# Two consecutive norms folded into one scaling, and key-group stores issued two groups ahead of their loads

**Profile.** The page is one execution under the profiler, slowest core; times in us unless marked ns, Lnnn a source line. Parts: engine busy times, 40 slices in busy tenths (PEclk is TensorE's granted clock), DMA queues, the critical chain, the costliest instruction groups (busy, mean ns, idle before and its releaser), DMA issues.

```text
span 1277.2 us, 30811 instructions
## 1 busy us (share of the span) xinstructions
PE 1143.4 (90%) x10820; PEld 422.4 (33%) x10820; DVE 1081.8 (85%) x1254; ACT 1014.0 (79%) x1885; POOL 174.0 (14%) x230
## 2 busy tenths in 40 slices
PE   2878889999998999899999989998999998968997
PEld 1445322222222222222222222222222222433776
DVE  8777799999998999899899989998999992035997
ACT  1573678999997999799889989998999999766442
POOL 5445300000000000000000000000000000002886
PEclk9786899999998999899999999999999999979999
DMA  6322201010101010101010101011110241002100
GB/s 172 112 77 67 56 16 42 16 41 16 42 16 43 16 42 16 43 16 43 19 40 18 54 25 34 25 33 28 31 35 23 63 60 38 1 1 91 69 24 17
DMA packets 40437, 51.72 MB, mean 40 GB/s; under 512 B 15499, under 2 KB 29957, under 8 KB 40159
## 3 DMA queue, kind: packets, MB, share of 16 engines
q1 hardware_dynamic: 39335, 49.62, 14.4%
q10 hardware_dynamic: 952, 0.07, 0.1%
HBM read 38.93 MB, written 10.74 MB: 39 GB/s over the span
## 4 chain that ended last, share of the span: by engine, by line
PE 40%; DVE 34%; issue 10%; ACT 7%; SPq 3%; POOL 3%; DMA 2%; ACTq 0%; DVEq 0%; POOLq 0%
DVE space L924 28%; PE AC L1287 17%; PE PS L1274 11%; PE PS L1195 6%; ACT probs L740 4%; POOL probs L582 3%; DVE k_op L1081 2%; DMA k_parts<-space 2%; SPq L328 1%; PE PS L1412 1%; SPq L340 1%; ACT q_exp L709 1%; PE PS L1162 1%; PE PS L1438 1%; SPq L330 1%
## 5 line engine op out<-in xcount | busy, mean ns | idle before, releaser
L740 ACT ACTIVATE probs<-PS 128x512 f32<-128x512 f32 x1600 | 865.4, 595 | 102.3 <-PE PS L1274 71.7
L924 DVE TENSOR_REDUCE space<-PS 128x2 f32<-128x1024 f32 x780 | 861.0, 1174 | 58.7 <-PE PS L1195 57.8
L1287 PE MATMUL AC<-probs,v_head 128*32 128x256 f32 x6400 | 512.2, 394 | 2.4 <-ACT probs L740 0.6
L1274 PE MATMUL PS<-q_exp,k_op 64*128 64x512 bf16 x1600 | 314.3, 389 | 49.6 <-ACT q_exp L709 16.4
L1195 PE MATMUL PS<-k_op,q_max 64*128 64x512 bf16 (+1 forms) x1560 | 294.3, 375 | 12.1 <-DVE space L924 11.8
L1287 PEld LDWEIGHTS AC<-probs,v_head 128*32 128x32 f32 x6400 | 128.3, 108 | 245.6 <-issue 134.4
L1274 PEld LDWEIGHTS PS<-q_exp,k_op 64*128 64x128 bf16 x1600 | 76.8, 92 | 397.0 <-ACT probs L740 348.5
L542 POOL TENSOR_TENSOR mparts<-negmax,zero 128x8 bf16<-128x8 f32 x15 | 3.4, 229 | 725.1 <-DVE negmax L932 725.1
L1195 PEld LDWEIGHTS PS<-k_op,q_max 64*128 64x128 bf16 x1560 | 77.4, 93 | 65.9 <-DVE space L924 29.5
L582 POOL TENSOR_TENSOR probs<-k_op 128x512 f32<-128x512 f32 x64 | 79.7, 1277 | 130.7 <-ACT k_op L781 129.5
L1081 DVE TENSOR_TENSOR k_op<-PS,space 128x1024 f32<-128x1024 f32 x64 | 74.4, 1217 | 12.6 <-PE PS L1426 9.4
(11 more groups left out here) (207 smaller groups left out, 492.1 us busy)
## 6 DMA issues: line engine op xcount, KB each, us to landing
k_op<-k_parts SPq DMA_DIRECT2D x30, 312.0 KB
k_op<-k_parts SPq DMA_DIRECT2D x30, 192.0 KB
k_parts<-space SPq DMA_DIRECT2D x36, 128.0 KB, 2.4
k_op<-k_parts SPq DMA_DIRECT2D x30, 96.0 KB
v_all<-la_parts SPq DMA_DIRECT2D x24, 96.0 KB
space<-lb_parts SPq DMA_DIRECT2D x16, 128.0 KB, 7.2
q_parts<-space SPq DMA_DIRECT2D x7, 256.0 KB, 3.0
q_max<-q_parts SPq DMA_DIRECT2D x32, 56.0 KB
```

What stands on the lines that cost most here:

```text
L740: s.activation(probs[:, j % PR, hf * HALF:(hf + 1) * HALF], ST[:, ring(j, hf) % 3, :], ACT.Exp).then_inc(exp_done, 1)
L924: v.tensor_reduce(blockmax_v[par][:, c, kb, :], MU[:, u % 2 * 2:u % 2 * 2 + 2, 0:w], axis=AX.X, op=ALU.max).then_inc(mx_done, 1)
L1274: p.matmul(ST[:, ring(j, hf) % 3, :], k_op[par][rows, j * 128:(j + 1) * 128], q_exp[par][rows, :], start=True, stop=True).then_inc(st_done, 1)
L1287: ins = p.matmul(AC[32 * q:32 * q + VW, c0:c1], v_head[par][:, j, :], probs[:, j % PR, hf * HALF + c0:hf * HALF + c1], start=(k == 0 and p ...
```

**Old kernel.**

| | us |
|---|---|
| median of 3 runs | 1279.53 |
| lowest, highest | 1278.93, 1280.51 |
| profiled execution: time, span | 1279.3, 1277.2 |

**Task.**

```python
def layernorm(x, eps=1e-05):
    m, v = mean(x), var(x)
    return (x - m) / sqrt(v + eps)

# attention: the input is layernorm(x), and is normed again
xn  = (z - mean(z)) * rsqrt(var(z) + 1e-5) * ln_g + ln_b        # z = layernorm(x)
xfn = (ctx - mean(ctx)) * rsqrt(var(ctx) + 1e-5) * tln_g + tln_b
q, k, v = xn @ q_w + q_b, xfn @ k_w + k_b, xfn @ v_w + v_b      # 16 heads of 8
w = softmax(q k^T / sqrt(8), over the keys)
x = x + w v

# experts: the input is layernorm(x) again, here with an RMS norm behind it
t = z * rsqrt(mean(z * z) + 1e-6) * norm_w                      # z = layernorm(x)
probs = softmax(t @ gate_w.T); two best experts, renormalised
h1, h3 = t @ w1.T + 2 (t @ a1.T) @ b1.T, t @ w3.T + 2 (t @ a3.T) @ b3.T   # per expert
x = x + sum over experts of weight * (silu(h1) * h3 @ w2.T + low-rank part)
```

**Modification.** The second norm of x is no pass of its own any more. The variance of layernorm(x) is v / (v + eps1), so both norms together are (x - mean) / sqrt(v (1 + eps2) + eps1 eps2), up to terms that are smaller still for the second eps; the kernel takes that root on ScalarE, its reciprocal on VectorE, and one step of refinement (r = r (1.5 - 0.5 r r val)) in four small operations. At the end the same form stands for the layer norm with the RMS norm behind it. The transposes there wait for single tiles. In the prologue the order of VectorE's work changes too: the statistics of the first context tiles stand ahead of the scaling of x, and the first normed context group ahead of q. ScalarE issues all its small loads before its first root. SyncE issues the store of group gi+2 right behind the load of group gi, with two semaphores for the stores by turns; the stores of groups 0 and 1 stand ahead of the first load, and the load of q_exp comes later.

```diff
--- before.py
+++ after.py
@@ -236,9 +236,9 @@
         names = ("const_ready masks_ready pool_step x_in w_in qw_in cols_in ctx_in_s ctxl_in ffn_in "
                  "z_ready rows_ready masks0_ready bn_done sd_done xt_ready xn_ready q_ps q_ready q_hi q_mid q_res q_lo "
                  "k_copied cvar_done csd_done cstat_ready cn_ready cn_act_ready ct_ps kn_ready k_ps k_hi k_res k_mid k_lo "
-                 "v_ps v_ready k_stored q_stored lt_ps lt_ready lk_ps lk_ready lv_ps lv_ready lrep_ready "
+                 "v_ps v_ready q_stored lt_ps lt_ready lk_ps lk_ready lv_ps lv_ready lrep_ready "
                  "ls_ps ls_ready prep_ps prep_ready prep_sum masked_ready "
-                 "lz_ready lp_ready lpt_ps lpt_ready y_ps y_sum var1_done sd1_done zt_ready sq_done ms_done sd2_done "
+                 "lz_ready lp_ready lpt_ps lpt_ready y_ps y_sum var1_done sd1_done "
                  "tn_ready tt_ps tt_ready lg_ps lg_sub lg_exp h_ps silu_ready act_ready "
                  "bt_split b_stored b_loaded la_ps la_hi la_mid la_res_done la_ready la_stored base_ps base_ready uv_ready "
                  "down_ps down_used out_ready out_stored").split()
@@ -247,6 +247,7 @@
         y_stored = [sem(f"y_stored{i}") for i in range(2)]
 
         kg_loaded = [sem(f"kg_loaded{i}") for i in range(2)]
+        kg_stored = [sem(f"kg_stored{i}") for i in range(2)]
         y_loaded = sem("y_loaded")
         la_loaded = [sem(f"la_loaded{e}") for e in range(E)]
         q_loaded = sem("q_loaded")
@@ -338,23 +339,25 @@
                 sp.wait_ge(S["k_hi"], gi + 1)
                 for j in range(3):
                     sp.dma_start(k_parts[:, j * DH:(j + 1) * DH, n0:n0 + w],
-                                 k_split[c % 2][:, j, o:o + w]).then_inc(S["k_stored"], 16)
+                                 k_split[c % 2][:, j, o:o + w]).then_inc(kg_stored[gi % 2], 16)
 
             store_k(0)
             sp.wait_ge(S["q_stored"], 7 * 16)
             sp.wait_ge(S["rows_ready"], 1)
             load_q(q_max[0], 0, qm_loaded)
-            load_q(q_exp[0], 0, q_loaded)
+            store_k(1)
 
             for gi in range(NB):
                 n0, w = group(gi)
-                if gi >= 1:
-                    store_k(gi)
-                sp.wait_ge(S["k_stored"], 48 * (gi + 1))
+                sp.wait_ge(kg_stored[gi % 2], 48 * (gi // 2 + 1))
                 if gi >= 2:
                     sp.wait_ge(kg_loaded[gi % 2], 64 * (gi // 2))
                 load_k(0, 0, n0, w, kg_loaded[gi % 2])
+                if gi + 2 < NB:
+                    store_k(gi + 2)
                 if gi == 2:
+                    load_q(q_exp[0], 0, q_loaded)
+                if gi == 4:
                     sp.wait_ge(qm_loaded, 32)
                     sp.wait_ge(S["rows_ready"], 2)
                     load_q(q_max[1], 1, qm_loaded)
@@ -593,16 +596,11 @@
                 act.dma_start(cols[0:w, i:i + 1], v.rearrange("(p a) -> p a", a=1)).then_inc(S["cols_in"], 16)
 
             act.dma_start(qw_sb[:, :], q_w).then_inc(S["qw_in"], 16)
-            load_vector(0)
-            load_vector(1)
-
+            for i in range(6):
+                load_vector(i)
+            act.dma_start(ctx_left[:, :], ctx_in[0, NM:NK, :]).then_inc(S["ctxl_in"], 16)
             act.wait_ge(S["bn_done"], 1)
             s.activation(rx[:, 0, :], mvx[:, :, 1], ACT.Sqrt).then_inc(S["sd_done"], 1)
-            for i in range(2, 6):
-                load_vector(i)
-            act.dma_start(ctx_left[:, :], ctx_in[0, NM:NK, :]).then_inc(S["ctxl_in"], 16)
-            act.wait_ge(S["bn_done"], 2)
-            s.activation(rx[:, 1, :], mvx[:, :, 1], ACT.Sqrt).then_inc(S["sd_done"], 1)
 
             act.wait_ge(S["cols_in"], 6 * 16)
             for hf in range(2):
@@ -645,7 +643,7 @@
                 c, o = gi // 2, (gi % 2) * MB
                 act.wait_ge(S["k_ps"], gi + 1)
                 if gi >= 4:
-                    act.wait_ge(S["k_stored"], 48 * (gi - 3))
+                    act.wait_ge(kg_stored[gi % 2], 48 * (gi // 2 - 1))
                 s.activation(k_split[c % 2][:, 0, o:o + w], SCB[:, 2 + gi % 2, 0:w], ACT.Copy).then_inc(S["k_hi"], 1)
 
                 act.wait_ge(S["q_lo"], 1)
@@ -752,13 +750,6 @@
 
             act.wait_ge(S["var1_done"], 1)
             s.activation(rx[:, 0, :], mvx[:, :, 1], ACT.Sqrt).then_inc(S["sd1_done"], 1)
-            for a in range(TA):
-
-                act.wait_ge(S["zt_ready"], a + 1)
-                ins = s.activation(tmp[:, a, :], zt[:, a, :], ACT.Square, accum_out=gs[:, 0, a:a + 1])
-            ins.then_inc(S["sq_done"], 1)
-            act.wait_ge(S["ms_done"], 1)
-            s.activation(rx[:, 1, :], gs[:, 0, :], ACT.Sqrt).then_inc(S["sd2_done"], 1)
             for hf in range(2):
                 act.wait_ge(S["tt_ps"], hf + 1)
                 s.activation(t_t[:, hf * HALF:(hf + 1) * HALF], SCB[:, hf, :], ACT.Copy,
@@ -792,7 +783,7 @@
                 ins.then_inc(dve_link, 1)
                 dve.wait_ge(dve_link, n)
 
-            def stats(src, eps):
+            def stats(src, scale, shift):
 
                 for a in range(TA):
                     v.bn_stats(bnx[:, a, :], src[:, a, :])
@@ -800,25 +791,21 @@
                 for a in range(TA):
                     v.bn_aggr(mvx[:, a, :], bnx[:, a, :])
                 link(v.memset(statl[:, 3:4], 0.0))
-                v.tensor_scalar(mvx[:, :, 1], mvx[:, :, 1], eps, None, ALU.add).then_inc(S["bn_done"], 1)
-
-            def normalise(dst, src, i):
-                link(v.reciprocal(rx[:, i, :], rx[:, i, :]))
+                return v.tensor_scalar(mvx[:, :, 1], mvx[:, :, 1], scale, shift, ALU.mult, ALU.add)
+
+            def normalise(dst, src, done):
+                r, t, val = rx[:, 0, :], rx[:, 1, :], mvx[:, :, 1]
+                link(v.reciprocal(r, r))
+                link(v.tensor_tensor(t, r, r, ALU.mult))
+                link(v.tensor_tensor(t, t, val, ALU.mult))
+                link(v.tensor_scalar(t, t, -0.5, 1.5, ALU.mult, ALU.add))
+                link(v.tensor_tensor(r, r, t, ALU.mult))
                 for a in range(TA):
-                    ins = v.tensor_scalar(dst[:, a, :], src[:, a, :], mvx[:, a, 0:1], rx[:, i, a:a + 1],
-                                          ALU.subtract, ALU.mult)
-                link(ins)
+                    v.tensor_scalar(dst[:, a, :], src[:, a, :], mvx[:, a, 0:1], rx[:, 0, a:a + 1],
+                                    ALU.subtract, ALU.mult).then_inc(done, 1)
 
             dve.wait_ge(S["x_in"], 16)
-            stats(x_sb, LN_EPS)
-            dve.wait_ge(S["sd_done"], 1)
-            normalise(z_sb, x_sb, 0)
-            stats(z_sb, LN_EPS)
-            dve.wait_ge(S["sd_done"], 2)
-            link(v.reciprocal(rx[:, 1, :], rx[:, 1, :]))
-            for a in range(TA):
-                v.tensor_scalar(z_sb[:, a, :], z_sb[:, a, :], mvx[:, a, 0:1], rx[:, 1, a:a + 1],
-                                ALU.subtract, ALU.mult).then_inc(S["z_ready"], 1)
+            stats(x_sb, 1.0 + LN_EPS, LN_EPS * LN_EPS).then_inc(S["bn_done"], 1)
 
             def ctx_stats(j0, j1):
 
@@ -844,17 +831,14 @@
 
 
             dve.wait_ge(S["ctx_in_s"], 16)
+            bn_tiles(0, TE)
+            dve.wait_ge(S["sd_done"], 1)
+            normalise(z_sb, x_sb, S["z_ready"])
             dve.wait_ge(S["ctxl_in"], 16)
-            bn_tiles(0, TE)
             link(v.bn_stats(bnl[:, :], ctx_left[:, :]))
             link(v.bn_aggr(statl[:, 0:2], bnl[:, :]))
             link(v.tensor_scalar(statl[:, 1:2], statl[:, 1:2], LN_EPS, None, ALU.add))
             ctx_stats(0, TE)
-
-            dve.wait_ge(S["q_ps"], 1)
-            dve.wait_ge(S["cols_in"], 6 * 16)
-            link(v.tensor_scalar(q_t, SC[:, 1, :], cols[:, QB:QB + 1], QSCALE, ALU.add, ALU.mult))
-            dve.sem_inc(S["q_ready"], 1)
             dve.wait_ge(S["csd_done"], 1)
             link(v.reciprocal(stat[:, 3, 0:TE], stat[:, 2, 0:TE]))
             link(v.reciprocal(statl[:, 3:4], statl[:, 2:3]))
@@ -862,6 +846,10 @@
                                  ALU.subtract, ALU.mult))
             dve.sem_inc(S["cstat_ready"], 1)
             ctx_norm(0)
+            dve.wait_ge(S["q_ps"], 1)
+            dve.wait_ge(S["cols_in"], 6 * 16)
+            link(v.tensor_scalar(q_t, SC[:, 1, :], cols[:, QB:QB + 1], QSCALE, ALU.add, ALU.mult))
+            dve.sem_inc(S["q_ready"], 1)
 
             dve.wait_ge(S["q_hi"], 1)
             v.tensor_tensor(split_r[:, :, :].rearrange("p i n -> p (i n)"), q_t, q_split[:, 0, :],
@@ -996,26 +984,9 @@
                 link(v.tensor_tensor(x_sb[:, a0:a1_, :], x_sb[:, a0:a1_, :], tmp[:, a0:a1_, :], ALU.add))
 
 
-            for a in range(TA):
-                v.bn_stats(bnx[:, a, :], x_sb[:, a, :])
-            link(v.memset(statl[:, 3:4], 0.0))
-            for a in range(TA):
-                v.bn_aggr(mvx[:, a, :], bnx[:, a, :])
-            link(v.memset(statl[:, 3:4], 0.0))
```

(18 more changed lines are left out.)

**Outcome.** New time over old: 1.0114, so slower.

The changed kernel takes 1295.73 us (median of 4 runs, 1292.25 to 1296.82) against 1280.02 us before (4 runs, 1278.93 to 1283.1). The ratio is 1.0114, 95% interval 1.0088 to 1.0140: it is slower, by 15.7 us in the medians. The profiled execution took 1296.82 us, with a span of 1295.1 us.

What follows compares the result with a forecast made beforehand. The prediction took the engines, VectorE and TensorE, to set the stages' pace once the landing wait went. Its terms, -1 - 6.3 + 2 - 3 = -8.3 us, all on the path, gave 1271 us, range 1264 to 1277.

Steps and rivals of the forecast that it cites:

- 5.8 us a group in the stages: First-block stages: with the 1.7 us landing wait gone, VectorE and TensorE set the pace, 5.8 us a group instead of 6.48.
- -6.3 us: First-block stages: the saving over nine groups from going at 5.8 us a group instead of 6.48.
- First load later by 2 us: Start of the first-block stages: the first load, now behind the second store, starts later, +2 us.
- The half clock: Stages: more of them at half the clock, 2 us each in seven, would give 1285 us; chance of slower 0.05.
- The prologue: Ahead of the heads: small tensor_scalar held to about 19.1 us, z some 0.3 us earlier, first keys about 1 us forward: -1.
- The end: End norm: squares, root, reciprocal and scaling go, four small operations come; transposes end about 1146.7 instead of 1149.6: -3 us.
- the two terms: Before and behind the heads: first keys 1 us earlier (-1) and end transposes done earlier (-3).

**Why the prediction was wrong.**

**Main cause.** The change was slower since issuing the stores two groups ahead closed a loop of waits over two groups. The load of group g+1 stands behind the store of group g+2 in SyncE's queue; this store needs the keys of group g+2; TensorE makes those only behind the first block unit of group g-1; and this unit needs the load of group g-1. One trip of 17.0 us therefore moves two groups on, 8.5 us a group, where the queue's own order took 6.5 us. With nothing but the block maxima moved one stage further behind the keys, so that a trip spans three groups, the same order of stores took 1265.33 us instead of 1295.73; in the kernel before the same move gave 1276.35 against 1279.16 us, which is within the noise. With the norms changed and the order of the stores left as it was the kernel took 1272.88 us, so the order of the stores alone costs about 22 us. Between the profiled executions of these two kernels the heads start 23 us apart: 4 us of it is a later first block unit, 19 us is the slower pace of the stages. In the kernel before the loop spans three groups: by an estimate, the changed kernel's trip of 17.0 us and the 1.7 us of waiting for a landing make 6.2 us a group, just below the 6.5 us of the queue.

**The step that failed: 5.8 us a group in the stages.** The prediction took the 1.7 us that SyncE's queue waited for a landing, and the busy shares of TensorE and VectorE (5.4 us of 6.5), and let the engines set the pace once that wait was gone. Both readings were right. What was missing was the question that a store moved ahead raises: when is its data ready, and what stands ahead of that? A queue that issues in order makes every later load wait for what the earlier store waits for; here SyncE's queue stood 40.5 us for parts of the keys. The path can be read from the kernel's order of work. In the changed kernel a trip was 11.0 us from the landed load to the store (TensorE 5.5 us, the hand-over to ScalarE 0.8 us, ScalarE 3.5 us, GpSimd 1.2 us), 2.0 us of stores, 2.3 us of loads up to the last one and 1.8 us until it landed: 17 us for two groups, above twice 6.5. The term "-6.3 us" came out as a loss: from the first unit to the end of the stages 108.7 us instead of 90.0. That the engines can go at about the forecast pace once nothing else holds them was right: with the block maxima one stage further behind, a group took 5.6 us.

**First load later by 2 us: too small.** The prediction added 2 us since the first load stands behind the second store. The first load went out at 45.18 us instead of 42.95, but this 2.2 us is what was left after the prologue had brought the first store 2.3 us forward. With the same prologue and the old order of stores the first load went out at 40.63 us: the new order cost it 4.6 us.

**The half clock: a danger rightly named, but not the main cause.** The prediction named more stages at half the clock as the way to a slower time, 1285 us. The granted clock in the stages fell only from 0.79 to 0.74, and TensorE's busy time there grew by 4.3 us of the 18.7. In a trip, TensorE's five pieces take 5.5 us at 1.2 GHz (granted clock 0.50 from 84 to 88 us), and 3.2 us at 2.4 GHz, as the changed kernel with the longer distance shows (1.00 from 60 to 68 us). By an estimate from these a trip at the full clock would be about 14.7 us, still above twice 6.5: the loop alone makes the stages longer, and the low clock adds to it. With a fifth slot for the transposed context, which takes the products of v out of the trip, two trips with the clock at 0.88 took 14.5 and 14.0 us, also above 13.0. Whether the waits in turn hold the clock down is only in part separated: from 60 to 120 us the longer distance raised it from 0.79 to 0.94 in the changed kernel, where the waits for loads went, and from 0.85 to 0.91 in the kernel before, where they stayed.

**The prologue: right sign, the wrong operation held, and more gained.** The prediction expected a small tensor_scalar of the new chain to be held by GpSimd's second fill of k_op, z to be ready 0.3 us earlier and the first keys 1 us. Instead the small one slipped in at 12.93 us, and the eight large scalings behind it were held (6.82 us for work that took 2.14 us at the end of the kernel). z was ready at 20.5 us instead of 21.8, and the first store of keys went out at 36.83 us instead of 39.16. The Trainium skill, "SBUF — State Buffer", section "Who interferes with whom", says that a tensor_scalar in a mode with two ports and a GpSimd instruction shut each other out for the whole instruction, and that a tensor_tensor isn't held by a GpSimd instruction that only writes. The trace agrees: tensor_scalars ended within 0.04 us of GpSimd's fills, at 10.82 and 13.45 us, while a tensor_tensor at 13.48 us, during a fill, took its 0.17 us.

**The end: right.** 3 us were forecast, and from the statistics to the end of the transposes it took 6.5 us instead of 9.3. With the norms changed and the old order of stores, prologue and end together were worth 6.3 us in the medians, against the 4 us of the two terms. Its profiled execution shows where: the heads start 2.4 us earlier (135.1 us instead of 137.6), where 1 was forecast, and the end norm is 2.8 us shorter. The remaining 1 us was not placed.

**What to carry to other kernels.**

Before an issue is moved ahead in an in-order queue, write down what it waits for, and follow that back through the order of every engine until it comes to an issue that stands behind it in the same queue. If it does, divide the length of the trip by the number of groups it spans; that is a floor for the pace, beside the busy times and the queue's own. Here the distance between producer and consumer had to grow with the distance between store and load. The longer distance alone gave nothing that can be told from noise (1276.35 against 1279.16 us). The earlier stores alone cost about 22 us (1295.73 against 1272.88 us, both with the new norms). Both together took 1265.33 us, 7.5 us less than the norms alone. No run had the new norms and the longer distance with the old order of stores, so how much of these 7.5 us needs the earlier stores is not shown.

**What the runs showed of the hardware.**

Tensor_scalars stand still while GpSimd fills a large tile: in the kernel before a small one took 3.00 us and ended with the fill. New is how much hangs on a few tenths of a microsecond. The small one that began at 12.93 us ended at 13.45, as a short fill did (13.41), and got through ahead of nearly all of the large fill that began at 13.36 us. The next, begun at 13.68 us, waited about 5 us. The sum of single durations says little there; where an operation falls against the fill decides. That these two exclude each other is read from starts and ends that coincide in the traces, and no run moved the fill.
